# The attention half rewritten: keys interleaved with the maximum pass, 1024-wide maximum groups, both masks on GpSimd

**Profile.** The page is one execution under the profiler, slowest core; times in us unless marked ns, Lnnn a source line. Parts: engine busy times, 40 slices in busy tenths (PEclk is TensorE's granted clock), DMA queues, the critical chain, the costliest instruction groups (busy, mean ns, idle before and its releaser), DMA issues. The chain is left out here.

```text
span 3220.3 us, 41843 instructions
## 1 busy us (share of the span) xinstructions
PE 2998.1 (93%) x13536; PEld 1826.0 (57%) x13536; DVE 2646.0 (82%) x3764; ACT 1740.7 (54%) x1877; POOL 1488.8 (46%) x823
## 2 busy tenths in 40 slices
PE   7999999999999999899997899998989998999997
PEld 6788887878777767678774433333333333333332
DVE  6888887888888867888888989897979797988931
ACT  5666666666666566566653044544444444444454
POOL 4555554455543434355432044454445444444454
PEclk9999999999999999999998599999999999999998
DMA  9999998999988867699971233332323232242211
GB/s 362 354 345 350 340 335 316 339 353 332 341 312 314 288 243 285 213 345 354 331 278 49 95 111 99 100 108 86 111 82 109 86 108 93 79 131 83 82 56 43
DMA packets 134504, 679.71 MB, mean 211 GB/s; under 512 B 13088, under 2 KB 18592, under 8 KB 68768
## 3 DMA queue, kind: packets, MB, share of 16 engines
q1 hardware_dynamic: 132640, 675.33, 58.9%
q10 hardware_dynamic: 1664, 1.72, 0.2%
HBM read 674.90 MB, written 2.10 MB: 210 GB/s over the span
## 5 line engine op out<-in xcount | busy, mean ns | idle before, releaser
L550 DVE TENSOR_TENSOR adj_lo<-raw,adj_hi 128x2048 fp32r<-128x2048 f32 x512 | 1197.9, 2360 | 248.0 <-ACT adj_hi L370 239.4
L370 ACT ACTIVATE adj_hi<-raw 128x2048 fp32r<-128x2048 f32 x512 | 977.8, 1916 | 486.5 <-DMA raw<-adj_t_dram 318.8
L880 POOL TENSOR_TENSOR E<-E 128x1024 f32<-128x1024 f32 x256 | 632.0, 2489 | 802.0 <-PE psum L1054 802.0
L949 ACT ACTIVATE E<-psum 128x512 f32<-128x512 f32 x1024 | 579.9, 596 | 665.0 <-PE psum L1045 651.0
L1170 DVE CUSTOM_DVE_ANT_0 masked<-psum,mask_q 128x512 bf16<-128x512 f32 x1024 | 648.9, 685 | 48.6 <-PE psum L1010 43.5
L450 PE MATMUL psum<-adj_hi,x_hi 128*128 128x512 f32 x2048 | 587.0, 409 | 41.3 <-POOL x_lo L333 20.6
L1045 PE MATMUL psum<-QB,K 98*128 98x512 f32 x1024 | 572.8, 593 | 0.0
L457 PE MATMUL psum<-adj_lo,x_hi 128*128 128x512 f32 x2048 | 555.5, 393 | 15.5 <-DVE adj_lo L550 15.0
L453 PE MATMUL psum<-adj_hi,x_lo 128*128 128x512 f32 x2048 | 558.4, 395 | 4.2 <-issue 4.2
L1010 PE MATMUL psum<-K,QA 96*128 96x512 f32 x1024 | 442.6, 484 | 46.4 <-DVE maxima L1170 34.6
L450 PEld LDWEIGHTS psum<-adj_hi,x_hi 128*128 128x128 f32 x2048 | 385.4, 191 | 151.5 <-issue 39.1
(11 more groups left out here) (141 smaller groups left out, 2019.6 us busy)
## 6 DMA issues: line engine op xcount, KB each, us to landing
raw<-adj_t_dram SPq DMA_DIRECT2D x448, 1024.0 KB, 7.0
raw<-adj_dram SPq DMA_DIRECT2D x64, 1024.0 KB, 7.1
raw_q<-adj_dram SPq DMA_DIRECT2D x128, 512.0 KB, 3.6
raw_t<-adj_t_dram SPq DMA_DIRECT2D x128, 512.0 KB, 4.2
out_dram<-y SPq DMA_DIRECT2D x8, 256.0 KB, 2.5
w_sb<-weights_dram ACTq DMA_DIRECT2D x1, 960.0 KB, 8.9
X<-x_dram SPq DMA_DIRECT2D x1, 256.0 KB, 3.2
rows<-bias_rows_dram ACTq DMA_DIRECT2D x3, 64.0 KB, 11.3
```

Source lines behind the costliest of these rows:

```text
L370: act.activation(adj_hi[:, slot, :], raw[:, slot, :], ACT.Copy, **sums)\
L550: nc.vector.tensor_tensor(adj_lo[:, slot, :], raw[:, slot, :], adj_hi[:, slot, :].bitcast(F32), ALU.subtract)\
L880: pool.tensor_tensor(E[:, q % 2, part_], E[:, q % 2, part_], E[:, 2, part_], ALU.add)\
L949: act.activation(E[:, exp_slot(t), h * CHUNK:(h + 1) * CHUNK], bank(h % 2), ACT.Exp)\
```

**Timings so far.**

| what | value |
|---|---|
| time, median of 3 runs | 3215.24 us (3215.11 to 3224.3) |
| span of the profiled execution | 3220.3 us |
| TensorE busy over the span | 2998.1 us (93%) |
| VectorE busy | 2646.0 us (82%) |
| ScalarE busy | 1740.7 us (54%) |
| GpSimd busy | 1488.8 us (46%) |
| chain that ended last | TensorE 27%, VectorE 12%, issue 6%, ScalarE 1% |

**Computes.**

```python
q = (x @ Wq + bq).reshape(n, H, C)
k = (x @ Wk + bk).reshape(n, H, C)
v = (x @ Wv + bv).reshape(n, H, C)
attn = jnp.einsum('nhc,mhc->hnm', q, k) / np.float32(np.sqrt(C))
mask = adj == 0.0
neg = jnp.where(mask[None], -jnp.inf, attn)
m = jnp.max(neg, axis=-1, keepdims=True)
all_inf = jnp.isneginf(m)
e = jnp.where(mask[None], 0.0, jnp.exp(neg - jnp.where(all_inf, 0.0, m)))
denom = jnp.sum(e, axis=-1, keepdims=True)
alpha = e / jnp.where(denom == 0.0, 1.0, denom)
out = jnp.transpose(jnp.einsum('hnm,mhc->hnc', alpha, v), (1, 2, 0)).reshape(n, C * H)
x_r = x @ Ws + bs
beta = jax.nn.sigmoid(jnp.concatenate([out, x_r, out - x_r], axis=-1) @ Wb)
return beta * x_r + (1.0 - beta) * out      # then layernorm(x + this)
```

**Patch.** Attention half only. Keys and values of the eight key chunks are interleaved with the maximum pass of chunk 0 (`opening`), which also makes the queries of chunks 0 and 1 and the first two groups of chunk 1. A side score is now 1024 keys wide: two matmuls into two banks, one reduction; the ring is two slots of two banks. Sides are spread evenly, two scores in each tile of 512 queries x 128 keys, and `sum_values` stands after both tiles of a pair. mask_t and mask_q are made on GpSimd, between the additions of exponentials. The row maximum is one negated reduction (the hi/lo pair of extra rows becomes one row), queries have three buffers and no copy, and several PSUM reads move from VectorE to ScalarE. Loops over chunks are unrolled on every engine.

```diff
-        raw_q = sb("raw_q", [P, 2, 2 * CHUNK])
-        mask_q = sb("mask_q", [P, 2, N], BF16)
-        masked = sb("masked", [P, 4, CHUNK], BF16)
+        raw_q = sb("raw_q", [P, 2, WIDE])                 # WIDE = 1024
+        mask_q = sb("mask_q", [P, MASKS, WIDE], BF16)     # MASKS = 4
+        masked = sb("masked", [P, 2, WIDE], BF16)
...
             @block.gpsimd
+                def make_mask_t(p):
+                        pool.wait_ge(raw_t_in[p % 2], 16 * (p // 2 + 1))
+                        at_least(pool, scores_done, HEADS * 2 * (p - 1))
+                        pool.tensor_scalar(mask_t[:, p % 2, :, :], raw_t[:, p % 2, :, :], 0.0, -BIG,
+                                           ALU.is_equal, ALU.mult).then_inc(mask_t_ready, 1)
+                def make_mask_q(g):
+                    pool.wait_ge(raw_q_in[g % 2], 16 * (g // 2 + 1))
+                    if g >= MASKS:
+                        pool.wait_ge(side_read_dve, SIDE_DVE[("score", g - MASKS, HEADS - 1)])
+                    pool.tensor_scalar(mask_q[:, g % MASKS, :], raw_q[:, g % 2, :], 0.0, -BIG,
+                                       ALU.is_equal, ALU.mult).then_inc(mask_q_ready, 1)
...
                 for c in range(NC):
                     for q in range(PAIRS):
+                        if c + q > 0:
+                            add_pair(PAIRS * c + q - 1)
+                            make_mask_t(PAIRS * c + q + 1)
+                        if PAIRS * c + q + FIRST_MASKS < GROUPS:
+                            make_mask_q(PAIRS * c + q + FIRST_MASKS)
...
             @block.tensor
+                def iteration(c, q):
+                    items = score_items(PAIRS * (c + 1) + q + LEAD)
+                    for half in range(2):
+                        t = 2 * q + half
                         score(c, t, 0)
                         score(c, t, 1)
+                        if items:
+                            side(items[2 * half])
                         score(c, t, 2)
+                        if items:
+                            side(items[2 * half + 1])
                         score(c, t, 3)
+                    for item in extras(c, q):
+                        side(item)
+                    sum_values(c, 2 * q)
+                    sum_values(c, 2 * q + 1)
+                    if c + q > 0:
+                        count_pair(PAIRS * c + q - 1)
...
             @block.vector
+                    if kind == "score":
+                        mask_q_made(dve, g)
+                        dve.wait_ge(side_done, SIDE_NUMBER[item] + 1)
+                        nc.vector.tensor_tensor_reduce(
+                            out=masked[:, SIDE_NUMBER[item] % 2, :], in0=side_slot(item),
+                            in1=mask_q[:, g % MASKS, :], scale=1.0, scalar=-BIG / 10,
+                            op0=ALU.add, op1=ALU.max, accum_out=maxima[:, t, h, k2:k2 + 1])\
+                            .then_inc(side_read_dve, 1)
...
+                    nc.vector.tensor_reduce(spread[:, t % 2, :, 96], maxima[:, t, :, :], AX.X, ALU.max, negate=True)\
+                        .then_inc(spread_ready, 1)
```

More of the change, by code:

```diff
@@ L48 @@
 BIG = 1e30
+WIDE = 2 * BANK
+WIDES = N // WIDE
+MASKS = 4
 (UV1, UV2, UV3, VU1, VU2, VU3, WMSG, WIR, WIZ, WIN, WHR, WHZ, WHN, LIN, LOUT) = range(15)
@@ L725, in graph_kernel @@
         PAIRS = NT // 2
-        PREP = HEADS + QT * (HEADS * KC + 1) + 2
-        FINISH = 2
-        DIVIDE_AT, LOGIT_AT, GATE_AT, MIX_AT, XR_AT, TURN_AT, NORM_AT = 3, 8, 9, 11, 12, 14, 16
+        LAST_NORMS = 10
+        KEY_BANK, KEY_RING = 1, 3
+        OUT_BANK, DEN_BANK = 2, 3
+        SIDE_BANK, SIDE_RING = 4, 2
+        GROUPS = NC * QT * WIDES
+        LEAD = 2
+        FIRST_MASKS = QT * WIDES + LEAD
+        DIVIDE_AT, MIX_AT, NORM_AT, STORE_AT = 2, 8, 14, 15
         def bank(b):
@@ L733, in bank @@
             return psum[:, b * BANK:(b + 1) * BANK]
[L735 to L772, removed]
-            return order
@@ L775, in side_base, with rows_of, group_of, score_items @@
[L775 to L779, removed]
+        def rows_of(c):
+            return slice(c * CHUNK, (c + 1) * CHUNK)
+        def group_of(g):
+            c, i = divmod(g, QT * WIDES)
+            return (c, i % QT, i // QT) if c == 0 else (c, i // WIDES, i % WIDES)
+        def score_items(g):
+            return [("score", g, h) for h in range(HEADS)] if g < GROUPS else []
@@ new lines, in extras @@
+        def extras(c, q):
+            found = []
+            if c + 1 < NC and q in (2, 6, 10, 14):
+                found.append(("maximum", c + 1, (2, 6, 10, 14).index(q)))
+            if c + 2 < NC:
+                if q == 3:
+                    found.append(("x", c + 2))
+                if q in (4, 5, 8, 9):
+                    found.append(("query", c + 2, (4, 5, 8, 9).index(q)))
+                if q == 12:
+                    found.append(("xr", c + 2))
+            if c > 0 and q == 7:
+                found.append(("logit", c - 1))
+            if c > 0 and q == 11:
+                found.append(("turn", c - 1))
+            return found
@@ new lines, in key_steps, with opening @@
+        def key_steps(kc):
+            steps = [("key", kc, h) for h in range(HEADS)] + [("value", kc)]
+            if kc + 1 < KC:
+                steps.insert(1, ("keys_x", kc + 1))
+            if kc < 2:
+                steps += [("first_query", kc, h) for h in range(HEADS)] + [("first_xr", kc)]
+            return steps
+        def opening():
+            order = [("keys_x", 0)] + key_steps(0) + key_steps(1)
+            for k2 in range(WIDES):
+                rest = key_steps(2 * k2 + 2) + key_steps(2 * k2 + 3) if k2 + 1 < WIDES else []
+                count = len(rest)
+                for u in range(QT * HEADS):
+                    order.append(("score", QT * k2 + u // HEADS, u % HEADS))
+                    order += rest[u * count // 16:(u + 1) * count // 16]
+                    if k2 == WIDES - 1 and u % HEADS == HEADS - 1 and u > HEADS:
+                        order.append(("maximum", 0, u // HEADS - 1))
+            for g in range(LEAD):
+                order += score_items(QT * WIDES + g)
+                if g == 0:
+                    order.append(("maximum", 0, QT - 1))
+            return order
@@ new lines, in side_items @@
+        def side_items():
+            items = [item for item in opening() if item[0] in ("score", "maximum")]
+            for c in range(NC):
+                for q in range(PAIRS):
+                    items += score_items(PAIRS * (c + 1) + q + LEAD) + extras(c, q)
+            return items + [("logit", NC - 1), ("turn", NC - 1)]
+        RING_KEYS = [item for item in opening()
+                     if item[0] in ("key", "value", "first_query", "first_xr")]
+        SIDES = side_items()
+        KEY_NUMBER = {item: n for n, item in enumerate(RING_KEYS)}
@@ new lines, in graph_kernel, with counts @@
+        SIDE_NUMBER = {item: n for n, item in enumerate(SIDES)}
+        def counts(items, kinds):
+            mine = [item for item in items if item[0] in kinds]
+            return {item: n + 1 for n, item in enumerate(mine)}
+        KEY_HI = counts(RING_KEYS, ("key", "first_query"))
+        KEY_ACT = counts(RING_KEYS, ("first_xr",))
+        KEY_DVE = counts(RING_KEYS, ("key", "value", "first_query"))
+        SIDE_HI = counts(SIDES, ("query",))
+        SIDE_ACT = counts(SIDES, ("maximum", "x", "xr", "logit"))
@@ new lines, in graph_kernel, with key_was_read, side_was_read, mask_q_made @@
+        SIDE_DVE = counts(SIDES, ("score", "query", "turn"))
+        def key_was_read(engine, item):
+            if item in KEY_ACT:
+                engine.wait_ge(key_read_act, KEY_ACT[item])
+            else:
+                engine.wait_ge(key_read_dve, KEY_DVE[item])
+        def side_was_read(engine, item):
+            if item in SIDE_ACT:
+                engine.wait_ge(side_read_act, SIDE_ACT[item])
+            else:
+                engine.wait_ge(side_read_dve, SIDE_DVE[item])
+        def mask_q_made(engine, g):
+            engine.wait_ge(mask_q_ready, g + 1)
@@ L781, in exp_slot, with key_slot, side_slot @@
+        def key_slot(item):
+            return bank(KEY_BANK + KEY_NUMBER[item] % KEY_RING)
+        def side_slot(item):
+            first = SIDE_BANK + 2 * (SIDE_NUMBER[item] % SIDE_RING)
+            return psum[:, first * BANK:(first + 2) * BANK]
         def exp_slot(t):
             return (t // 2) % 2 if t % 2 == 0 else 2
-        def logit_at(with_prep):
-            return [item for items in side_order(with_prep, True) for item in items].index(("logit",))
         with nc.Block() as block:
@@ L808, in body @@
[L808 to L823, removed]
-                            store(c - 1)
@@ L836, in _, with load_t @@
[L836 to L841, removed]
+                def load_t(p):
+                    if p < NC * PAIRS:
+                        c, q = divmod(p, PAIRS)
```

(284 more changed lines are left out.)

347 lines of the change are left out of this document (67 added, 280 removed).

**Outcome.** Run time went up by 30.6%.

The changed kernel takes 4203.86 us (median of 4 runs, 4199.16 to 4204.64) against 3215.56 us before (median of 4): a ratio of 1.306, with a 95% interval of 1.304 to 1.308. It is 988 us slower, and all of that lies in the chunks of the attention half: the first exponential starts at 1847.8 us (1860.0 before), the last at 4173.7 (3190.3 before).

A forecast was written before the change was run, and what follows sets the result against it. The prediction took the chunks as bound by TensorE in order with VectorE, then by TensorE's exchange with ScalarE. From 3215 us it took 105 for seven chunks and 15 for the opening: 3095 us, between 3045 and 3150.

The forecast's parts named there:

- The step that failed: In the chunks, GpSimd with two masks has 7.4 us a pair, below TensorE's 9.8, so masks fit behind the additions.
- The price of a mask: On GpSimd, a mask of 1024 should take about 1.2 us, from a one-input copy of 606 ns for 512 elements.
- the last chunk: The last chunk has no maximum pass and was said to stay as it is.
- The way to be slower: GpSimd masks cost 3.2 us, giving 11.4 us a pair and about 3275 us; slower by over 0.3%: chance 0.06.
- TensorE's pace: In the chunks, 9.8 us a pair against 10.75, 157 us a chunk; seven chunks give back about 105 us.
- the exchange with ScalarE: In the chunks, what is left for TensorE once VectorE no longer holds it up, estimated at 9.8 us a pair.
- VectorE's share: In the chunks, VectorE's busy time falls from about 85% to about 65%, so it no longer holds up TensorE.
- A reduction of 1024: On VectorE, a 1024-wide reduction takes an estimated 1.22 us, against 685 ns for 512.
- The opening: VectorE is the limit there, with 87.2 us of reductions; masks leaving and keys overlapping reductions save about 15 us.

**Why the prediction was wrong.**

The prediction was 3095 us, 120 us faster; the kernel became 988 us slower. The main cause is the place of the maximum pass's mask in GpSimd's program: it is made in the very iteration that uses it, behind an addition that waits for the end of the iteration before. That closes a ring: one turn, followed in the trace, went through GpSimd (12.2 us), VectorE (1.3) and TensorE (8.1), and on average a pair of tiles took 20.0 us instead of 10.9. With that mask made one pair earlier and nothing else altered the kernel took 3415.44 us instead of 4203.86, although GpSimd did the same work. The second cause is the price of a mask on GpSimd. Either one alone was enough to make the kernel slower than the 3213.76 us before: with the place mended the price alone gave the 3415.44 us, with masks cut to a quarter of their columns the place alone gave 3584.16 us, and only with both edits it took 3072.6 us.

**The step that failed: "with two masks GpSimd has 7.4 us of work a pair, below TensorE's 9.8, and the masks fit behind the additions."** It compared loads and took the slower engine as the pace. That holds when each engine can run ahead of the others. Here "behind the additions" was the fault: behind the addition means after the value sums, and the side scores that need the mask stand before the next value sums. The times of the three engines are then added, not compared. The full diff showed it: GpSimd's loop makes mask p + 18 after the addition of pair p - 1, and TensorE's iteration p makes the scores of group p + 18, so the lead is nil. Four mask buffers do not help when the program fills the next one only in the iteration that needs it. The price would not have saved the step: masks of a quarter of the columns took 1.07 us each, less than the 1.2 us forecast, and in the same order the kernel still took 3584.16 us.

**The price of a mask was wrong by three times.** It was put at 1.2 us from a copy of one input (606 ns for 512 elements). It measured 3.63 us, the same in the opening and in the chunks (3628 to 3672 ns for the mask of the maximum pass). In the turn that was followed VectorE was idle for 14.4 us until the second mask was done, and both masks took 3.63 us all the same, so it is the instruction and not a disturbance by VectorE. The Trainium skill, page "GPSIMD Engine Reference", section 3.1, gives 1.03 cycles an element for a body of up to two operations, and with the 1.2 GHz that it uses there an estimate of 0.9 us for 1024 elements; this trace shows 3.63 us, and the measurement decides. With the order mended the price alone keeps GpSimd nearly full at 12.7 us a pair, and the kernel is 202 us over the one before. It also reaches the last chunk, which the prediction left as it is: a pair there takes 8.6 us instead of 7.6, some 16 us in all.

**The way to be slower was named, with too small a sum.** The sentence on a mask of 3.2 us gave 11.4 us a pair and 3275 us, at 6 chances in 100. It had nearly the right price and still added up GpSimd's load alone. With the true price and no ring the measured 12.7 us a pair and 3415.44 us show what that way comes to; the ring, with what it does to TensorE's clock, costs the other 788 us.

**What was right.** With VectorE relieved, TensorE's pace was forecast at 9.8 us a pair; it measured 9.7 with the ring cut and the masks cheap, and 9.8 with the mask of the maximum pass on VectorE. The number was in part luck: the prediction gives no sum for it, and the reason it names, the exchange with ScalarE, shows only a little in the kernel with the mask made earlier and the masks cut (from 2400 to 2420 us ScalarE has 6% of the chain of work, TensorE nearly all the rest). VectorE's share was put at about 65% and measured 58% there. A reduction of 1024 was put at 1.22 us and measured 1223 ns. With that one mask on VectorE, made ahead, the kernel took 3112.61 us, inside the range given for the change. The opening gave back 12 us instead of the 15 forecast (the first exponential at 1847.8 us against 1860.0). With those masks back on VectorE the first exponential came at 1864.0 us, which points to the masks as what the opening gained.

**What to carry to other kernels.**

Before loads are compared, follow one item round: for every wait between engines that run in program order, ask in which iteration the awaited thing is made and what stands before it there. If the way round comes back to the same item within one iteration, the times of the engines on it are added; making one of them an iteration earlier cuts the ring, and here that was one number. In a profile the sign is that every engine is idle much of the time and the releasers name each other in a circle. An elementwise operation is priced on GpSimd from the same kind of instruction there, not from a copy.

**What was not expected of the hardware.**

The same mask instruction (compare and multiply, float32 to bf16, 1024 elements) has a median of 689 ns on VectorE and 3629 ns on GpSimd, while a float32 addition of two tiles of that size on GpSimd takes 2378 ns: there the mask with one input is slower than the addition with two. Whether the compare, the second operation or the cast costs it no run shows. On VectorE the mask is not always that cheap: in the kernel before its median was 690 ns too, but the mean over two chunks was 1272 ns and the longest took 2889 ns.

The ring also slowed TensorE's own part. In the turn of the ring that was followed in the trace the granted clock was 1.00 from 2609.0 to 2613.3 us, before TensorE's wait of 7.7 us, and 0.60 from 2621.2 to 2629.4 us, behind it; behind the wait of the next turn (2642.8 to 2651.0 us) it was 0.50, the lower of the two levels, 1.2 and 2.4 GHz. Before the wait a mask product and its score took 0.39 and 0.58 us in the timeline; after it they took 0.65 and 0.99 us. In the chain the steps after the wait are 0.45 and 0.43 us, where the kernel with the mask of the maximum pass on VectorE, at a granted clock of 1.00, shows 0.23 and 0.24 us. The Trainium skill, page "TensorE: Matmul & The Clock Gate", Part 1, states that the array runs at half its clock when it has not been busy of late, and the trace agrees: the mean granted clock is 0.75 in these stretches, against 1.00 where the ring is cut and the masks are cheap. Had the 8.1 us on TensorE run at the full level, a turn would be up to some 3 to 4 us shorter; that is an estimate from the granted 0.60 and 0.50, and no run takes the clock apart from the wait.
